# Last experts of a vision tower: gate weighing and down projection lag the products by six and seven steps, and the norm ahead of them uses a GpSimd power

## The diff under test

For the last experts (`gated`) the weighing of a slot now stands six steps behind its products in the list (three before) and its down product seven (four before). The first experts keep three and four. The number of buffers stays as it was: eight of `hid`, five of `gate_wide`. In the norm the ScalarE square root and the VectorE reciprocal are replaced by a GpSimd `pow` with exponent -0.5, and VectorE computes the variances of both groups before it scales the first one.

```diff
@@ split_norm_stage
+        power = sb("power", [P, G])
+        power_set = sem("power_set")
...
             def _(pool):
+                pool.memset(power[:, :], -0.5).then_inc(power_set, 1)
+                pool.wait_ge(power_set, 1)
+                for g in range(NG):
+                    pool.wait_ge(var_ready, g + 1)
+                    pool.tensor_tensor(stat(1, g), stat(0, g), power[:, :], ALU.pow).then_inc(sd_ready, 1)
                 for g in range(NG):
                     pool.wait_ge(high_ready, g + 1)
                     pool.tensor_tensor(part(g, LOW), xn[:, g, :, :], part(g, HIGH), ALU.subtract).then_inc(low_ready, 1)
...
             def _(dve):
-                n = 0
                 for g in range(NG):
                     dve.wait_ge(sq_ready, g + 1)
                     dve.tensor_reduce(stat(0, g), sq[:, g % 2, :, :], AX.X, ALU.add).then_inc(v_step, 1)
-                    dve.wait_ge(v_step, n + 1)
+                    dve.wait_ge(v_step, g + 1)
                     dve.tensor_scalar(stat(0, g), ...).then_inc(var_ready, 1)
+                n = NG
+                for g in range(NG):
                     dve.wait_ge(sd_ready, g + 1)
-                    dve.reciprocal(stat(2, g), stat(1, g)).then_inc(v_step, 1)
-                    dve.wait_ge(v_step, n + 2)
-                    dve.tensor_tensor(xn[:, g, :, :], rows(g), stat(2, g)..., ALU.mult).then_inc(v_step, 1)
-                    dve.wait_ge(v_step, n + 3)
+                    dve.tensor_tensor(xn[:, g, :, :], rows(g), stat(1, g)..., ALU.mult).then_inc(v_step, 1)
+                    dve.wait_ge(v_step, n + 1)
                     dve.tensor_tensor(xn[:, g, :, :], xn[:, g, :, :], gain..., ALU.mult).then_inc(v_step, 1)
-                    n += 4
+                    n += 2
                     dve.wait_ge(v_step, n)
                     dve.tensor_copy(part(g, HIGH), xn[:, g, :, :]).then_inc(high_ready, 1)
...
             def _(act):
-                for g in range(NG):
-                    act.wait_ge(var_ready, g + 1)
-                    act.activation(stat(1, g), stat(0, g), ACT.Sqrt).then_inc(sd_ready, 1)
...
-def moe_steps(per_block, shared, early, blocks, normed):
+def moe_steps(per_block, shared, early, blocks, normed, lag):
...
-    for b in range(total + 7):
+    for b in range(total + lag + 4):
...
-        n = b - 3
+        n = b - lag
         if 0 <= n < total and n % per_block >= shared:
             steps.append(("gate", n, 0))
...
-        n = b - 4
+        n = b - lag - 1
         if 0 <= n < total:
             steps.append(("down", n, 0))
...
-        nb, k = divmod(b - 6, per_block)
+        nb, k = divmod(b - lag - 3, per_block)
...
@@ moe_stage
-    EARLY, GB = (3, 5) if gated else (1, 4)
-    steps = moe_steps(PER, shared, EARLY, NB, XT is not None)
+    EARLY, GB, LAG = (3, 5, 6) if gated else (1, 4, 3)
+    steps = moe_steps(PER, shared, EARLY, NB, XT is not None, LAG)
```

More of the change, by code:

```diff
@@ L482, in _ @@
                     dve.tensor_reduce(stat(0, g), sq[:, g % 2, :, :], AX.X, ALU.add).then_inc(v_step, 1)
-                    dve.wait_ge(v_step, n + 1)
+                    dve.wait_ge(v_step, g + 1)
                     dve.tensor_scalar(stat(0, g), stat(0, g), 1.0 / C / X_SCALE ** 2, eps / X_SCALE ** 2,
                                       ALU.mult, ALU.add).then_inc(var_ready, 1)
+                n = NG
+                for g in range(NG):
                     dve.wait_ge(sd_ready, g + 1)
-                    dve.reciprocal(stat(2, g), stat(1, g)).then_inc(v_step, 1)
-                    dve.wait_ge(v_step, n + 2)
-                    dve.tensor_tensor(xn[:, g, :, :], rows(g), stat(2, g).unsqueeze(2).broadcast_to([P, G, C]), ALU.mult).then_inc(v_step, 1)
-                    dve.wait_ge(v_step, n + 3)
+                    dve.tensor_tensor(xn[:, g, :, :], rows(g), stat(1, g).unsqueeze(2).broadcast_to([P, G, C]), ALU.mult).then_inc(v_step, 1)
+                    dve.wait_ge(v_step, n + 1)
                     dve.tensor_tensor(xn[:, g, :, :], xn[:, g, :, :], gain.unsqueeze(1).broadcast_to([P, G, C]),
                                       ALU.mult).then_inc(v_step, 1)
-                    n += 4
+                    n += 2
                     dve.wait_ge(v_step, n)
```

## The computation

```python
def _rmsnorm(v, w):
    return v * jax.lax.rsqrt(jnp.mean(v * v, axis=-1, keepdims=True) + EPS_RMS) * w   # EPS_RMS = 1e-06
...
flat = _rmsnorm(x, ln2_w).reshape(-1, Cx)                  # C = 64
probs = jax.nn.softmax(flat @ router_w.T, axis=-1)         # 8 experts
tp, ti = jax.lax.top_k(probs, TOPK)                        # TOPK = 2
tp = tp / (jnp.sum(tp, axis=-1, keepdims=True) + 1e-09)
weights = jnp.sum(tp[..., None] * jax.nn.one_hot(ti, NE, dtype=flat.dtype), axis=1)
out = jnp.zeros_like(flat)
for e in range(NE):
    hh = jax.nn.silu(flat @ w1[e].T) * (flat @ w3[e].T)    # 170 hidden units each
    out = out + weights[:, e:e + 1] * (hh @ w2[e].T)
return x + out.reshape(Bx, Tx, Cx)
```

## Where the time went without the edit

| what | value |
|---|---|
| median of 3 runs | 858.43 us (855.73 to 935.59) |
| profiled execution: its own time / span of its slowest core (core 3) | 858.83 us / 857.0 us |
| spans of the 8 cores | 845.0 to 857.0 us |
| TensorE / VectorE / ScalarE / GpSimd busy over the span | 86% / 61% / 46% / 24% |
| norm ahead of the last experts: first square starts, last X written | 791.81 us, 800.02 us |
| last experts: first logits product, last down product ends | 801.13 us, 849.69 us |
| granted clock, 814 to 819 / 819 to 826 / 826 to 834 / 834 to 842 / 842 to 850 us | 1.00 / 0.67 / 0.86 / 1.00 / 0.79 |
| pitch of the step, last five products (VectorE starts 830.75 to 841.65 us, four steps) | 2.73 us |
| six later gate reads: first and last issue | 822.44 us, 839.4 us |

### One profiled run, no edit

How to read it: one execution, slowest core, us unless ns; L and a number is a source line. 1 busy time by engine, 2 the same in 40 slices (tenths; PEclk the granted TensorE clock), 3 DMA queues, 4 the chain that set the end, 5 groups by cost and what they waited for, 6 DMA issues and landing times. The chain is left out here.

```text
span 857.0 us, 10440 instructions; the slowest of 8 cores (845.0 to 857.0 us)
## 1 busy us (share of the span) xinstructions
PE 735.5 (86%) x3894; PEld 273.7 (32%) x3894; DVE 519.2 (61%) x932; ACT 391.2 (46%) x487; POOL 203.7 (24%) x239
## 2 busy tenths in 40 slices
PE   5853699999999999997899999589757999997576
PEld 2321133333333333332222222177543333322111
DVE  3757645656566565413568694625779999801555
ACT  2041644454454544555665565113334546586421
POOL 4620620202001010111934131223358101010100
PEclk9976799999999999997999999969966999999688
DMA  6000300000000000004624415050000000000063
GB/s 150 3 1 1 86 1 1 1 0 1 1 1 1 1 0 4 2 4 94 202 60 168 130 68 194 4 115 2 0 1 1 1 1 2 1 1 1 5 207 77
DMA packets 15146, 34.12 MB, mean 40 GB/s; under 512 B 5485, under 2 KB 7922, under 8 KB 14663
## 3 DMA queue, kind: packets, MB, share of 16 engines
q1 hardware_dynamic: 15096, 33.45, 13.9%
HBM read 32.55 MB, written 0.43 MB: 38 GB/s over the span
## 5 line engine op out<-in xcount | busy, mean ns | idle before, releaser
L949 DVE CUSTOM_DVE_ANT_0 at_with_bias<-at_max_ps,at_spread 128x1024 bf16<-128x1024 f32 x115 | 140.8, 1224 | 93.8 <-PE at_max_ps L943 93.8
L1114 ACT ACTIVATE at_probs<-at_exp_ps 128x1024 f32<-128x1024 f32 x128 | 124.3, 1021 | 137.0 <-PE at_exp_ps L1071 137.0
L1084 PE MATMUL at_o_ps<-at_probs,at_V 128*64 128x512 f32 x512 | 124.8, 608 | 0.0
L2051 DVE TENSOR_TENSOR moe_hidden<-moe_hidden,moe_gate_wide 128x2048 f32<-128x2048 f32 (+1 forms) x43 | 87.7, 2053 | 38.8 <-DMA moe_gate_wide<-moe_gates_scratch 37.9
L1070 PE MATMUL at_exp_ps<-at_Q,at_K 128*128 128x512 f16 x256 | 99.6, 389 | 0.1
L1071 PE MATMUL at_exp_ps<-at_Q_extra,at_K_extra 97*128 97x512 f16 x256 | 99.0, 387 | 0.0
L2202 ACT ACTIVATE moe_hidden<-moe_up,moe_b 128x1024 f32<-128x1024 f32 x72 | 76.9, 1112 | 45.3 <-PE moe_up L2127 44.3
L2159 PE MATMUL moe_o_ps<-moe_hidden,moe_w 128*64 128x512 f32 x332 | 84.2, 626 | 12.3 <-DVE moe_hidden L2051 11.7
L1697 ACT ACTIVATE at_probs<-at_exp_ps 128x1024 f32<-128x1024 f32 (+1 forms) x80 | 74.2, 939 | 40.4 <-PE at_exp_ps L1657 24.3
L563 POOL TENSOR_TENSOR ln_centred<-H,ln_stats 128x256 f32<-128x256 f32 (+1 forms) x11 | 14.0, 1269 | 275.7 <-DVE ln_stats L558 275.7
L1776 DVE TENSOR_REDUCE at_mx<-at_max_ps 128x1 f32<-128x512 f32 x112 | 70.4, 683 | 3.1 <-PE at_max_ps L1635 2.5
(11 more groups left out here) (325 smaller groups left out, 1015.6 us busy)
## 6 DMA issues: line engine op xcount, KB each, us to landing
moe_gate_wide<-moe_gates_scratch SPq DMA_DIRECT2D x40, 512.0 KB, 5.6
moe_whole<-moe_w_dram SPq DMA_DIRECT2D x2, 704.0 KB, 8.2
moe_whole<-moe_w_dram SPq DMA_DIRECT2D x2, 576.0 KB
moe_gate_wide<-moe_gates_scratch SPq DMA_DIRECT2D x6, 192.0 KB, 4.1
inv_rows<-x_rows_dram SPq DMA_DIRECT2D x4, 264.0 KB, 5.7
inv_chan<-x_chan_dram SPq DMA_DIRECT2D x2, 512.0 KB, 7.2
at_KT<-at_rest_dram SPq DMA_DIRECT2D x1, 1024.0 KB
moe_w<-moe_w_dram SPq DMA_DIRECT2D x1, 576.0 KB
```

Source lines behind the costliest of these rows:

```text
L949: return dve.tensor_tensor_reduce(self.with_bias[:, scratch, :], bank[:, :, :].rearrange("p a q -> p (a q)"), self.spread[:, start:start + ...
L1084: mm = pe.matmul(o_ps[half(a), :], V[:, tile, b, :], probs[:, n_pv % PROBS, a, :], start=(u == 0), stop=(u == UNITS - 1))
L1114: act.activation(probs[:, n % PROBS, :, :], exp_ps[n % 2][:, :, :], ACT.Exp, scale=1 / SCORE_SCALE).then_inc(exp_done, 1)
L2051: eng.tensor_tensor(tile, tile, gate_wide[:, (m - 1) % GB, :, :].unsqueeze(1).broadcast_to([P, TPU, B, QB]), ALU.mult).then_inc(weighted, 1)
```

## Forecast, written ahead of the run

The prediction took the gates' arrival, then TensorE at 2.73 us a step, as the bounds in the experts. Lag 7 us, minus 1 us of waits, plus 1.5 us from the norm: 7.5 to 8 us, giving 850.4 us (845.5 to 855).

## Timing with the edit

About level: a run takes 0.34% less time than it did.

| | before | changed |
|---|---|---|
| median of 14 runs | 857.32 us | 853.48 us |
| ratio of the changed kernel to the one before, 95% interval | | 0.9966 (0.9954 to 0.9978) |
| profiled execution: own time / span of its slowest core | 858.83 / 857.0 us (core 3) | 855.84 / 853.8 us (core 1) |
| spans of the 8 cores in that execution | 845.0 to 857.0 us | 844.8 to 853.8 us |

The kernel became 0.34% faster, which is 2.9 us of 857.3; 8 us had been forecast.

A forecast was written before the change was run, and what follows sets the result against it.

The forecast's parts named there:

- The first weighing no longer waits for its gates: Last experts, VectorE: with products 4, 5 and 6 first, the first weighing starts near 823.1 us; 4.91 us of idling goes.
- the forecast time: Last experts: products 2.31 us apart without weighing up to product 6, then products 7 to 10 at 2.73 us each.
- 7 us less from the lag: Last experts: the last down product ends near 842.8 us and not at 849.69, 7 us earlier.
- the last product was set to end where it starts: Last experts, TensorE: products 7 to 10 end near 832.9 us, leaving seven down products.
- TensorE was taken as the bound of the tail, at 1.41 us a down product: End of the last experts: seven down products left, 7 x 1.41 = 9.9 us, the last ending near 842.8 us.
- 1 us for the late gate reads: Last experts: the last gates are read only when a buffer comes free, later than before; 1 us of waits.
- 1.5 us from the norm: Norm: a 1.02 us power replaces the 1.28 us table load and the root, second group's power hidden; 1.5 us gained.
- The sum to the other side, 861 us: Norm and last experts: power 3.63 us, last six weighings held 1 to 2 us each, seven down products 1.97 us each.

## Looking back

### Why the prediction was wrong

The main cause of the measured 0.34% is that the longer lag removes a wait for the gates that was long on some cores and short on others. With the longer lag alone the kernel measured the whole of it, a ratio of 0.9966 (0.9948 to 0.9983) or 2.9 us. It hardly shortens the work: the stage, counted per core from the end of the attention to the last addition, goes from 58.11 to 57.73 us in the mean of the 8 cores. What it does is to level the cores. The kernel's time is that of the slowest core, and the standard deviation of the spans among the cores fell from 3.89 to 2.23 us. The new norm, alone at 0.9982 (0.9965 to 0.9999) or 1.5 us, shortens the stage more, to 56.21 us. The two do not add up to 4.4 us: with both the kernel measured 0.9966 again. The mean core did gain from both (its span fell by 1.6 us with the norm, 0.5 us with the lag and 2.0 us with both), but how much the norm adds to the kernel's time once the lag is long stays open.

Step by step:

- **The first weighing no longer waits for its gates: right.** The wait of 4.91 us on the slowest core was forecast to vanish. The first weighing of the changed kernel follows its product at once on all eight cores, and TensorE's idle time of 5.21 us on the slowest core before is 0.20 us on the slowest core after. With the wait goes the fall of TensorE's clock that came with it on seven of eight cores: the step behind the wait took 4.38 us in the mean, and takes 2.31 us. The products came in the forecast time: 2.31 us apart without weighing, and the last four steps together in 10.9 us (four of 2.73 us were forecast).
- **7 us less from the lag, taken whole off the kernel's time: this term failed.** Two things in it were wrong, and a third came out by luck. First, the base. The sum took the profile's slowest core, whose stage of 61.21 us and wait of 4.91 us were the worst of eight; the mean core had 58.11 and 3.33 us. A wait that differs from core to core by 1.58 to 4.91 us can't be taken off the kernel's time as one number: the next core becomes the slowest. That core gained much of what was forecast: in the executions with the lag alone and with both, core 3 took 57.36 and 55.24 us for the stage, 3.8 and 6.0 us less. The kernel gained 2.9 us.
- Second, **the last product was set to end where it starts.** Four pitches of 2.73 us from the start of product 6 (counted from 0) lead to the start of product 10, the last. The sum let seven down products start there at once. In the trace they start at 835.55 us, 2.4 us after product 10 starts (833.14), behind that product and the first of the weighings that are left. This alone makes the forecast of the lag 2.4 us too large on its own core: with the lag alone core 3 ended its last down product 55.28 us into the stage, where the sum, with its 1 us for waits, comes to 53.2.
- Third, **TensorE was taken as the bound of the tail, at 1.41 us a down product, and it is VectorE.** The 1.41 us was a mean over four down products on the slowest core, of which two ran at the lower clock (1.94 and 1.91 us); the same four took 4.48 us on the other seven cores and not 5.63. In the tail they follow VectorE's weighings at 1.15 us each. From the first of the seven to the end of the last it took 9.66 us in the mean (9.32 to 10.47), waits for gates included, against 9.9 us and 1 us for waits: luck, as the price was too high and the waits were too low.
- **What the longer tail costs.** Seven weighings stand behind the last product, three more than before. With the new norm in both, the longer lag ends the last product 5.75 us earlier in the mean (it starts 41.34 us into the stage and not 47.09), and the stretch from that start to the end of the stage grows from 9.1 to 14.2 us, by 5.1: 3.45 us for three weighings and 1.5 us of waits for late gate reads. Net, 0.66 us stays. With a lag of four the stage ends 2.28 us sooner (53.27 us), although 0.78 us of waiting for gates comes back; some 1.5 us of that is the late reads, which no longer wait there.
- **1 us for the late gate reads, which wait for a free buffer: too small.** It was 1.5 us in the mean of the cores; with eight gate buffers instead of five the stage was 1.7 us shorter on the six cores with a like clock.
- **1.5 us from the norm: right in kind, a part was missing.** The root's table load (1.28 us) goes, and the power takes 1.0 us on every core. The unfavourable sum had feared 3.63 us; in the trace before, that time belongs to a power of 128x8, and each of 128x4, as here, took 1.02 to 1.03 us. Missed was that the softmax's exponential then finds its table still loaded: a second load of 1.28 us is gone, of which 0.8 us show (logits products start 1.2 us earlier, the first `hid` product 2.0 us). That the kernel gained just 1.5 us with the norm alone is luck. The Trainium skill, page "ScalarE: Activation LUTs", section "Table sets: the hidden batching unit", says that an exponential and a root lie in different sets and that a load comes with each switch, while cheap functions lie in every set. By that the root costs two loads here, one into its table and one back. The trace agrees: three loads before, one after.
- **A part is given back to TensorE's clock.** The first `hid` product starts 2.0 us earlier, the fourth only 1.5 us, in the mean of the cores, and the step from the second to the third product is the difference (3.26 us before, 3.75 us after). On the slowest core of the changed kernel TensorE still ran its up products of 512 columns in 0.60 us from 809 to 813 us, where the slowest core before ran them in 0.39 us from 811.70 us on, and the second to third product took 3.95 us.
- **The sum to the other side, 861 us,** holds for about 1 us on each of six late weighings; with the 2 us that it names it would be some 868 us. None of its terms came: two weighings waited, 1.5 us together.

The range from 845.5 to 855 us held the median of 853.48 us, but the gain was 2.9 us and not 8.

### What to carry to other kernels

A wait at one place in the slowest core's profile is worth what it costs beyond the other cores; look at the same row on all cores, and at whether it grows with their arrival, before it is taken off the time. When a wait is hidden by doing other work first, the postponed work stands behind the last step: the lag should cover most of the wait and no more, here four steps (0.78 us of waiting left, stage 53.27 us) and not six (55.55 us). The buffers must last as long as the lag: with eight gate buffers in place of five the lag of six took 53.44 us. Here a single function of another ScalarE table cost two loads, one going and one coming back.

### What the runs showed of the hardware

TensorE's clock did not rise at the same place in the same program. With eight gate buffers, in one execution, core 3 had its full clock some 13 us into the stage and core 1 some 22 us. The windows of core 3, where the stage starts at 785.8 us (columns: window, its length, busy time and count of PE, PEld, DVE, ACT and POOL, granted clock, share of the DMA engines, GB/s):

```profile
794.00:798.00 4.00, 2.83 (x24) 0.83 (x24) 1.44 (x7) 1.71 (x5) 0.95 (x1) 0.50 0.09 20
798.00:802.00 4.00, 2.07 (x9) 0.42 (x8) 3.62 (x13) 2.19 (x3) 0.00 (x0) 0.88 0.00 0
```

and those of core 1, where it starts at 791.6 us:

```profile
802.00:806.00 4.00, 3.29 (x9) 0.39 (x8) 3.20 (x15) 2.56 (x3) 0.00 (x0) 0.50 0.00 0
806.00:810.00 4.00, 3.34 (x11) 0.75 (x10) 3.61 (x9) 1.02 (x1) 0.00 (x0) 0.50 0.00 0
810.00:814.00 4.00, 3.86 (x14) 1.35 (x12) 1.27 (x2) 1.72 (x3) 0.00 (x0) 0.59 0.03 8
```

Core 1 stayed at the lower of the two levels (1.2 GHz, a granted 0.50) through the same products, though TensorE was busy for 3.3 us of each 4. The fourth product started 21.7 us into the stage on core 3 and 23.6 us on core 1, and the stage took 52.11 and 53.85 us. From this pair the place of the rise is worth some 1.7 us, as much as the buffers. The Trainium skill, page "TensorE: Matmul & The Clock Gate", section "What's actually happening", says that one kernel can have a different number of slow matmuls from run to run; the two cores show such a difference within one execution.

In the kernels before and after, the first gate read took 3.9 to 6.4 us to land, and that is most of what made the wait differ. In the kernel before it was issued 24.2 to 24.4 us into the stage on every core. It landed after 3.9 to 4.5 us on the four cores that arrived first and after 5.5 to 6.4 us on the four that arrived last. A late arrival does not settle it: in the changed kernel core 1, the latest (791.67 us), had it in 4.4 us, and three cores that arrived at 785.0, 786.9 and 788.3 us had it in 6.1 to 6.4 us. No run here shows what decides between the two.
